# The projection of a spectral column stage, moved to 64-column tiles of the TensorE array

## The diff under test

Each product of `narrow` is split by its 128 stationary columns (64 real, 64 imaginary) into two of 64 columns, which write the lower and the upper 64 partitions of the same bank. The products of 64 rows thereby use four 64x64 tiles of the array, and their order goes around the four. Sums, tiles in memory, copies and all other stages stay.

```diff
                 for x, (n, jj, j) in enumerate(spans):
-                    nc.tensor.matmul(pw[:, n, C * jj:C * (jj + 1)], f[:, G % 2, 2 * n, j, :, :], w2[:, 2 * n, :],
-                                     start=(x < 2), stop=False)
-                for x, (n, jj, j) in enumerate(spans):
-                    rows = slice(REST * n, REST * (n + 1))
-                    last = nc.tensor.matmul(pw[:, n, C * jj:C * (jj + 1)], f[rows, G % 2, 1, j, :, :], w2[rows, 1, :],
-                                            start=False, stop=(x >= len(spans) - 2))
+                    for half in range(2):
+                        nc.tensor.matmul(pw[SIDE * half:SIDE * (half + 1), n, C * jj:C * (jj + 1)],
+                                         f[:, G % 2, 2 * n, j, half, :], w2[:, 2 * n, :], start=(x < 2), stop=False)
+                for jj in range(len(spans) // 2):
+                    j = spans[2 * jj][2]
+                    for n, half in ((0, 0), (1, 1), (0, 1), (1, 0)):
+                        rows = slice(REST * n, REST * (n + 1))
+                        last = nc.tensor.matmul(pw[SIDE * half:SIDE * (half + 1), n, C * jj:C * (jj + 1)],
+                                                f[rows, G % 2, 1, j, half, :], w2[rows, 1, :],
+                                                start=False, stop=(jj == len(spans) // 2 - 1))
                 last.then_inc(w_full, 1)
```

## The computation

```python
h = relu(_bn(einsum('bnc,hc->bnh', x, w1), ...))          # 96 -> 192 channels
X = fft(h, axis=1, norm='ortho')                          # over 4096 tokens
xr = relu(X.real * rd - X.imag * idg + rb)
xi = relu(X.imag * rd + X.real * idg + ib)
y = ifft(xr + 1j * xi, axis=1, norm='ortho').real
o = einsum('bnh,ch->bnc', y, w2)                          # 192 -> 96 channels
return _bn(o, ...)
```

## The kernel as it stood

| what | value |
|---|---|
| time, median of 3 runs | 3418.55 us (3411.22 to 3424.55) |
| the profiled execution: its time, its span | 3428.48 us, 3426.3 us |
| busy over the span: PE, DVE, ACT, POOL | 91%, 63%, 58%, 36% |
| column stage, first to last product of `frequencies` | 2381.4 to 2891.0 us |
| 2700 to 2800 us, busy: PE, PEld, DVE, ACT | 96.04, 89.81, 74.40, 69.02 us |
| granted clock there | 1.00 |
| mean granted clock of the span | 0.969 |

### One profiled run, no edit

How to read it: one execution, slowest core, us unless ns; L and a number is a source line. 1 busy time by engine, 2 the same in 40 slices (tenths; PEclk the granted TensorE clock), 3 DMA queues, 4 the chain that set the end, 5 groups by cost and what they waited for, 6 DMA issues and landing times. The chain is left out here.

```text
span 3426.3 us, 107665 instructions
## 1 busy us (share of the span) xinstructions
PE 3113.8 (91%) x39480; PEld 2487.9 (73%) x39480; DVE 2164.6 (63%) x6071; ACT 1984.4 (58%) x3233; POOL 1240.2 (36%) x1789
## 2 busy tenths in 40 slices
PE   6999999999999999999999789996999998677776
PEld 5888888888888888888888566664888888233333
DVE  3645646546556456455455376674767676799998
ACT  3555555555555555555455255564666666688887
POOL 4524424424334334244233165552000000355555
PEclk9999999999999999999999889998999999899999
DMA  2434544455265255344433586666756562967652
GB/s 85 69 60 92 82 79 94 62 92 103 46 113 87 56 94 87 69 91 72 81 65 61 99 280 200 194 173 152 175 136 154 135 156 74 235 159 167 146 126 63
DMA packets 369597, 390.75 MB, mean 114 GB/s; under 512 B 193607, under 2 KB 333995, under 8 KB 368811
## 3 DMA queue, kind: packets, MB, share of 16 engines
q1 hardware_dynamic: 369066, 383.77, 52.2%
HBM read 220.09 MB, written 163.58 MB: 112 GB/s over the span
## 5 line engine op out<-in xcount | busy, mean ns | idle before, releaser
L631 ACT ACTIVATE c_lin<-c_ph,c_coef 128x384 f32<-128x384 f32 x1152 | 719.1, 669 | 616.8 <-PE c_ph L486 613.3
L730 DVE TENSOR_TENSOR c_s<-c_lin,c_ph 128x384 f32<-128x384 f32 x1152 | 638.4, 554 | 521.4 <-ACT c_lin L631 515.5
L500 PE MATMUL c_pv<-c_w,c_s 128*64 128x96 f32 x13824 | 659.6, 250 | 0.0
L500 PEld LDWEIGHTS c_pv<-c_w,c_s 128*64 128x64 f32 x13824 | 587.4, 137 | 96.6 <-issue 96.6
L397 POOL CAST c_x_hi<-c_xn 96x384 fp32r<-96x384 f32 x384 | 192.6, 502 | 1119.6 <-ACT c_xn L623 1115.8
L481 PE MATMUL c_ph<-c_x_hi,c_w_hi 97*128 97x384 f32 x1152 | 430.0, 373 | 9.0 <-issue 7.5
L623 ACT ACTIVATE c_xn<-c_px,c_shift,c_rstd 96x384 f32<-96x384 f32 x384 | 254.2, 662 | 274.4 <-PE c_px L469 272.7
L399 POOL TENSOR_TENSOR c_x_lo<-c_xn,c_x_hi 96x384 fp32r<-96x384 f32 x384 | 385.6, 1004 | 30.8
L486 PE MATMUL c_ph<-c_x_lo,c_w_hi 97*128 97x384 f32 x1152 | 391.6, 340 | 0.7 <-issue 0.4
L482 PE MATMUL c_ph<-c_x_hi,c_w_lo 97*128 97x384 f32 x1152 | 389.0, 338 | 0.0
L481 PEld LDWEIGHTS c_ph<-c_x_hi,c_w_hi 97*128 97x128 f32 x1152 | 217.3, 189 | 145.3 <-issue 120.5
(11 more groups left out here) (143 smaller groups left out, 5407.2 us busy)
## 6 DMA issues: line engine op xcount, KB each, us to landing
rows<-r_seg SPq DMA_DIRECT2D x256, 192.0 KB, 2.9
zt<-c_u SPq DMA_DIRECT2D x384, 96.0 KB, 2.4
c_z<-zt SPq DMA_DIRECT2D x96, 384.0 KB, 6.7
m_a<-rows SPq DMA_DIRECT2D x96, 288.0 KB, 5.1
c_xl<-in_x SPq DMA_DIRECT2D x32, 768.0 KB, 5.3
c_res<-in_x SPq DMA_DIRECT2D x96, 256.0 KB, 4.2
t<-c_res SPq DMA_DIRECT2D x96, 256.0 KB, 3.1
r_t<-t SPq DMA_DIRECT2D x32, 768.0 KB, 5.2
```

The costliest lines, as they stand in the source:

```text
L500: last = nc.tensor.matmul(pv[SIDE * half:SIDE * (half + 1), i % 2, C * j:C * (j + 1)], s[:, i % 2, m, at:at + SIDE], w2[:, m, :], start=(m ...
L631: nc.scalar.activation(lin[:, m, :], ph[:, m, 0:BN], ACT.Identity, bias=coef[:, m, 1:2], scale=coef[:, m, 2:3]).then_inc(lin_ready, 1)
L730: nc.vector.tensor_tensor(s[:, i % 2, m, :], lin[:, m, :], ph[:, m, 0:BN], ALU.mult).then_inc(h_free, 1)
```

## A guess before measuring

The prediction took TensorE to bound the column stage. The projection falls from 177 to 132 us, 45 us less; minus 3 us for VectorE's chain, 42 us gained, giving 3376 us, range 3366 to 3397 us.

## On the chip

The edit saved 1.0% of the run time.

The changed kernel takes 3382.16 us (median of four runs, 3377.46 to 3387.43) against 3416.67 us for the kernel before (median of four runs as well), a ratio of 0.9898 with a 95% interval of 0.9880 to 0.9917: 34.5 us less, about 28 to 41 by the interval.

A forecast was written before the change was run, and what follows sets the result against it.

The forecast's parts named there:

- That TensorE bounds the stage, and a shorter projection moves the whole loop over ScalarE, VectorE and the back transform: Column stage: TensorE matmuls busy 96.04 of 100 us; the order of work closes a loop from projection to next projection.
- 42 ns for a 128-row product on 64-column tiles: Projection: 2112 products at the 42 ns the conv stage shows cost 88 us, against 116 us today.
- 21 ns for a 64-row product on four tiles: Projection: 2112 products at an estimated 21 ns on four 64x64 tiles cost 44 us, against 61 us today.
- four tiles that do not overlap: Projection's 64-row products: 2112 at 58 ns, 61 us more against 28 us less, about 3452 us; chance of slower 0.03.
- 3 us off for VectorE's chain: Ahead of the last back-transform products: VectorE's chain may become the later one, losing 3 us of the gain.
- nothing else off: Whole kernel: work, copies and transfers otherwise the same, with no further deduction from the gain.
- 45 us of shorter rows: Projection in the column stage: its products fall from 177 to 132 us, 45 us less.

## Review

### Why the prediction was right in its mechanism and 8 us too high in its gain

The main cause: in the column stage TensorE sets the pace, and the projection's full-array products there did not go at the pace of their 96 moving columns; what is left as the bound is the load of their 128 stationary columns, 110 ns a product. On 64-column tiles the loads of the two halves overlap, and the products run at the pace of their 96 moving columns, 84 ns for the two halves. This took 32.4 us off the column stage (509.6 to 477.2 us in the profiled executions), beside 34.5 us for the kernel (3416.67 to 3382.16 us). A product here is one instruction of the trace; two make one fp32 product of the program.

- **That TensorE bounds the stage, and a shorter projection moves the whole loop over ScalarE, VectorE and the back transform: right.** TensorE's matmuls were busy for 96 of 100 us, and each half of the change, run alone, gave its own gain: 17 us with only the 128-row products on 64-column tiles (3404.5 us against 3420.7 of the kernel before, measured beside it), 14 us with only the 64-row products on four tiles (3408.0 us). Together 31 us, near the 34.5 us of the full change.
- **42 ns for a 128-row product on 64-column tiles, taken from the conv stage: right.** 32 of them run from 2412.38 us for 1.54 us: less the 0.246 us of one, over 31 steps, that is 41.7 ns. The reason was tried: with 128 moving columns instead of 96 the old full-array row of 16 took 1.88 us instead of 1.85 (112 ns a product instead of 110), and the kernel 3420.75 us against 3420.7, so the moving columns did not bound it. On 64-column tiles they do: products with 192 of them in the conv stage take 79 ns each, against 42 ns with 96. That it was the load that bound the full-array product is what remains, and the rows of the loads fit: one of 128 columns began every 112 ns before, and the two halves of 64 take 78 ns together now. The Trainium skill, "TensorE: Matmul & The Clock Gate", section "Step-by-step: what each phase is for", says that the time of a weight load scales with the number of columns; the trace agrees in direction, with 192 ns for the record of a load of 128 columns and 137 ns for one of 64, but not in proportion.
- **21 ns for a 64-row product on four tiles, four in the time of a pair: right.** 32 of them last 0.89 us and one 0.243: (0.89 - 0.243) / 31 = 20.9 ns. The way in which the kernel would have become slower, four tiles that do not overlap, did not come about, with or without 64-column products ahead of them. That the old 64-row products, 116 ns for a pair, were bound by the same loads was not tried by itself.
- **3 us off for VectorE's chain, and nothing else off: the step that failed.** The forecast gain of 42 us was 45 us of shorter rows less these 3 us; 34.5 us came, and the interval of the ratio ends at 41. VectorE's chain cost nothing that shows: TensorE's wait ahead of the back transform was 0.37 us a time before and after (16.3 us in 44 waits, 15.9 us in 43), so it was luck that the 3 us moved the forecast toward the measured time. The missing term, put at nothing, is the change of tile form. Dividing the length of a row of equal products gives the pace inside it and leaves out what the engine pays at its ends. Before, a projection began on the full array, as the spectra's products ahead of it do, and had two changes of form; now it has three. The new one costs 0.09 us: the spectra's row of 12 lasts 1.43 us to the projection's start instead of 1.34, which is 12 x 0.112 and so held no such price. It comes with the 64-column tiles: a spectra row of 14 lasted 1.65 us where only the 128-row products had them and 1.56 us where only the 64-row products were changed. The other two changes of form became dearer as well. What a row lasts to the start of the next, less its products at their pace, is the price of leaving it: a full-array row followed by 64-row products cost 1.85 - 16 x 0.110 = 0.090 us, its 64-column successor 1.47 - 32 x 0.0417 = 0.136 us; the way back to the full array cost 1.07 - 16 x 0.058 = 0.142 us and now 0.83 - 32 x 0.0209 = 0.161 us. (The spectra's row behind it lasts 0.10 us longer than elsewhere too, 1.44 against 1.34 us for 12 products, but 1.53 against 1.43 us now, so this part cancels.) Together that is 0.155 us more for each of 80 projections, 12 us, and 45 - 12 = 33 us. In the stage as measured, from the first to the last product of the spectra, lie 76 of the 80, so 31 of its 32.4 us are found in the rows. The measured 3382.16 us still lies in the range of 3366 to 3397 us.
- **That changes of form have such a price was then shown directly.** With the same products in two passes, which adds two changes to each projection, 32 and 32 products took 2.61 us instead of 2.30: 0.31 us for two changes, 25 us for 80 projections. The kernel took 3411.2 us, 25 us more than the changed kernel by the ratios, its stage 502.1 us against 477.2, and TensorE's wait ahead of the back transform stayed at 0.37 us a time. The Trainium skill, "TensorEngine Tiling (Array Packing)", section "Key Properties", says that a change of the tiling mode, not merely of the tile, drains TensorE; the trace fits that, with 0.09 to 0.16 us a time here, though it shows the price and not the draining.

The granted clock has little part in it: from 2700 to 2800 us it was 1.00 (2.4 GHz) before and after. Two stretches of 50 us had 0.93 before (from 2500 and from 2650 us) and two 0.97 after (from 2500 and from 2600 us), which is 4 us at most.

### What to carry to other kernels

Where the rows of full-array fp32 products take nearly as long with 96 moving columns as with 128, as here, their moving columns do not set the pace, and two 64-column halves can be faster although the operand fills the array: 84 ns for the two here, against 110 ns. Work out the gain from the starts of whole rows, from the last row of the old form to the first of the next, not from the pace inside a row alone: each entry into another tile form has its price, so it pays on long rows, and least on the short ones. Here a row of 16 full-array products became 0.38 us shorter and one of 12 by 0.26 us, and the entry took 0.09 us of either. Keep products of one form together; splitting each projection here into two passes gave back 25 of the 34.5 us.

### What the runs showed of the hardware that was not expected

- Going from full-array products to 64-column tiles costs 0.09 us on this chip's TensorE, from 128x64 to 64x64 tiles and back 0.31 us for both, though neither shows as idle time in the timeline; only the starts of the rows tell.
- Each of the two instructions of a full-array fp32 product takes 110 ns with 96 moving columns and 112 ns with 128. On 64-column tiles it takes 42 ns with 96 and 79 ns with 192, two of them side by side.
